# A graph convolution as one region, norms fed bank by bank into the products behind them, and node tables made inside the message stage

## The diff under test

It does the following, with the same results.

1. The weight w2_msg @ w_upd[1] and the row msg_b2 @ w_upd[1] are made once, beside the computation of the flags.
2. `close_statistics`: last averages, root and reciprocal stand at the end of the block that makes the statistics.
3. The convolution on the fast path is one block, `convolve_by_counts`: norm, turn and first product bank by bank; split per bank; in the first spread VectorE finishes each block's sum (self loop, scale, bias, clean) and splits it per block for the second (into `h_t`) while TensorE sums later ones; TensorE starts the first two blocks of the second spread with the 21 of 25 parts that are ready first; in the second spread each bank is turned and multiplied as it is ready. Bias rows are added on VectorE, from rows spread over partitions.
4. Norm and tables of the message layer are at the head of `sum_window_messages`, in the same block: turn and p product bank by bank, q products, then the products of the update layer that need only h. GpSimd waits for the stores of p, SP loads the edges of the first 16 pairs between the stores of p and q, and the engines' loops wait for the stores of q.
5. The last block: mean, product with the combined weight, addition of the node part, relu, second product, addition to x, bank by bank.

```diff
+                pe.transpose(acc[:, BANK:BANK + D], w2_msg[:, :], ident[:, :])
+                pe.matmul(acc[0:1, 2 * BANK:2 * BANK + D], b_cols[:, 4:5], w_upd[:, 1, :], start=True, stop=True).then_inc(upd_turned.h, 1)
                 stream_ones(pe, LAST_BANK, WARM_SHORT)
                 pe.wait_ge(vec.h, vec.at(1))
                 pe.matmul(acc[0:1, 0:4], ones[:, 0:1], odd[:, :], start=True, stop=True).then_inc(sums.h, 1)
+                pe.wait_ge(upd_made.h, upd_made.at(2))
+                pe.matmul(acc[:, 3 * BANK:3 * BANK + D], w2_msg[:, :], w_upd[:, 1, :], start=True, stop=True).then_inc(upd_turned.h, 1)
...
+        def close_statistics(dve, done=0):
+            averages(dve, *banks()[-1][0::2]).then_inc(vec.h, 1)
+            dve.wait_ge(vec.h, vec.at(done + 1))
+            dve.tensor_scalar(rstd[:, :], mv[:, :, 1:2].rearrange("p b a -> p (b a)"), EPS, None, ALU.add).then_inc(vec.h, 1)
+            dve.wait_ge(rooted.h, rooted.at(1))
+            dve.reciprocal(rstd[:, :], std[:, :])
+        def root_of_variance(act):
+            act.wait_ge(vec.h, vec.at(2))
+            act.activation(std[:, :], rstd[:, :], ACT.Sqrt).then_inc(rooted.h, 1)
...
+                    in_turn(((turn, 0), (product, 1)))
+                    for d in range(NB):
+                        if d >= 8:
+                            pe.wait_ge(read_z.h, read_z.at(d - 7))
+                        for b in range(NB):
+                            if d == 0 and b % 4 == 0:
+                                pe.wait_ge(far.h, far.at(b // 4 + 1))
+                            last = add_block(sums_at(d), z_parts, d, b)
+                        last.then_inc(summed_z.h, 1)
+                    held = NB - 4
+                    for d in range(FIRST_TWO):
+                        pe.wait_ge(read_z.h, read_z.at(NB - 6 + d))
+                        for b in range(held):
+                            if d == 0:
+                                pe.wait_ge(far.h, far.at(BANKS + b + 1))
+                            add_block(next_at(d), next_parts, d, b)
+                    for d in range(NB):
+                        if d >= FIRST_TWO:
+                            pe.wait_ge(read_z.h, read_z.at((NB if d >= SPREAD_RING else NB - 6) + (d + 1 - SPREAD_RING if d >= SPREAD_RING else d)))
+                        for b in range(held if d < FIRST_TWO else 0, NB):
+                            if d == 0:
+                                pe.wait_ge(far.h, far.at(BANKS + b + 1))
+                            last = add_block(next_at(d), next_parts, d, b)
+                        last.then_inc(summed_z.h, 1)
+                        if d >= 5 and d % 4 == 1:
+                            turn_y((d - 5) // 4)
+                        if d >= 7 and d % 4 == 3:
+                            product_y((d - 7) // 4)
+                    for k in range(BANKS - 2, BANKS):
+                        turn_y(k)
+                        product_y(k)
...
+                    center(dve)
+                    in_turn(((scale, 0), (less_near, 1), (less_mid, 2)))
+                    dve.wait_ge(mean_done.h, mean_done.at(BANKS))
+                    dve.tensor_tensor(x_nm[:, :, :], x_nm[:, :, :], rows_of(2, NP), ALU.add).then_inc(x_biased.h, 1)
+                    in_steps(NB, ((collect, 0), (add_self, 1), (add_bias, 2), (clean, 3), (next_less_near, 4), (next_less_mid, 5)))
+                    in_steps(NB, ((collect_next, 0), (add_self_next, 1), (scale_next, 2), (add_x_when_made, 0)))
+                    for k in range(BANKS - 3, BANKS):
+                        add_x(k)
+                    close_statistics(dve)
```

```diff
+                    sp.wait_ge(p_out.h, p_out.at(4))
+                    store_p(0, 16)
...
+                    sp.wait_ge(p_out.h, p_out.at(BANKS))
+                    store_p(16, NB)
+                    for q in range(RING):
+                        edges(0, q, False)
+                    sp.wait_ge(far.h, far.at(4))
+                    store_q(0, 16)
+                    sp.wait_ge(far.h, far.at(BANKS))
+                    store_q(16, NB)
+                    sp.wait_ge(q_stored.h, q_stored.at(32))
+                    for q in range(RING):
+                        window(0, q)
...
                 @on(block.gpsimd)
                 def _(pool):
+                    pool.wait_ge(p_stored.h, p_stored.at(32))
...
+                    center(dve)
+                    dve.memset(agg_sum[:, :], 0.0)
+                    dve.wait_ge(mean_done.h, mean_done.at(BANKS))
+                    add_update_bias(dve)
+                    in_turn(((q_whole, 0), (q_less_near, 1), (q_less_mid, 2)))
+                    dve.wait_ge(q_stored.h, q_stored.at(32))
                     steps_of(dve, (windows, 0), (add, 4), (collect, 9))
...
+                    in_turn(((clean, 0), (p_from_psum, 1)))
+                    in_turn(((take_near, 0), (take_mid, 1)))
+                    in_turn(((u_from_psum, 0),))
+                    act.wait_ge(q_stored.h, q_stored.at(32))
                     steps_of(act, (out_of_psum, 0), (relu, 6))
...
+                    stream_ones(pe, LAST_BANK, WARM_SHORT)
+                    in_turn(((turn_norm, 0), (p_product, 1)))
+                    for k, c, w in banks():
+                        bank_read(BANKS + k - TABLE_RING)
+                        node_product(pe, table_bank(BANKS + k), c, w, w_msg_q).then_inc(q_made.h, 1)
+                    for k, c, w in banks():
+                        bank_read(2 * BANKS + k - TABLE_RING)
+                        update_product(pe, table_bank(2 * BANKS + k), c, w).then_inc(u_made.h, 1)
+                    pe.wait_ge(q_out.h, q_out.at(BANKS))
+                    pe.wait_ge(u_out.h, u_out.at(BANKS))
                     stream_ones(pe, T_AT // BANK, WARM_UP)
                     steps_of(pe, (turn_rows, 0), (total, 8), (product, 2), parts=[{"j": j} for j in range(G)])
...
-                for k, c, w in banks():
-                    dve.tensor_tensor(hid_t[:, c:c + w], agg_sum[:, c:c + w], mean_bc[:, c:c + w], ALU.mult).then_inc(first_mm.h, 1)
...
-                    pe.matmul(acc[:, c:c + w], w2_msg[:, :], hid_t[:, c:c + w], start=True, stop=False)
-                    pe.matmul(acc[:, c:c + w], b_rows[0:1, 5, :], cnt_bc[0:1, c:c + w], start=False, stop=True).then_inc(second_mm.h, 1)
...
+                in_turn(((average, 0), (add_nodes, 1), (add_x, 3)))
...
-        first_mm.passed(BANKS)
-        second_mm.passed(BANKS)
-        dense([(w_upd[:, 0, :], h_t), (w_upd[:, 1, :], agg_dst)], b_cols[:, 3:4], w2_upd[:, :], 3, False, store_x)
+                    act.wait_ge(hid_sum.h, hid_sum.at(k + 1))
+                    act.activation(hid_t[:, c:c + w], h_t[:, c:c + w], ACT.Relu, bias=b_cols[:, 3:4]).then_inc(hidden.h, 1)
...
+                stream_ones(pe, LAST_BANK, WARM_PAIR)
+                in_turn(((first, 0), (second, 2)))
```

More of the change, by code:

```diff
@@ L1393, in turn @@
                         o = BANK * (4 + k % 2)
-                        for b in range(w // P):
-                            last = pe.transpose(acc[:, o + b * P:o + b * P + P], n_nm[:, 4 * k + b, :], ident[:, :])
-                        last.then_inc(turned_out.h, 1)
-                    if with_norm and not rooted_before:
-                        stream_ones(pe, LAST_BANK, WARM_SHORT)
-                    in_turn(((turn, 0), (first, 1), (second, 2)) if with_norm else ((first, 0), (second, 1)))
+                        turn_nodes(pe, o, k, w).then_inc(turned_out.h, 1)
+                    stream_ones(pe, LAST_BANK, warm)
+                    in_turn(((turn, 0), (first, 1), (second, 2)))
                 @on(block.scalar)
@@ L1594, in build @@
-        with nc.Block(no_gpsimd_drain=True) as block:
-            @on(block.vector)
-            def _(dve):
-                dve.wait_ge(first_mm.h, first_mm.at(1))
-                dve.tensor_tensor(z_nm, acc[:, 0:NB * H2].rearrange("p (b f) -> p b f", f=H2), dinv_z, ALU.mult)
-            @on(block.tensor)
-            def _(pe):
-                for b in range(NB):
-                    last = pe.matmul(acc[:, b * H2:b * H2 + H2], h_t[:, b * P:b * P + P], w1_g[:, :], start=True, stop=True)
-                last.then_inc(first_mm.h, 1)
@@ new lines, in _ @@
+                    store_table(sp, p_table, p_nm[:, :, :])
+            for s, k in ((p_made, BANKS), (p_out, BANKS), (q_made, BANKS), (q_out, BANKS), (u_made, BANKS), (table_out, 16)):
+                s.passed(k)
+        near = signal("near")
+        left = signal("left")
+        mid = signal("mid")
+        far = signal("far")
+        z_made = signal("z_made")
+        z_scaled = signal("z_scaled")
+        self_added = signal("self_added")
+        biased = signal("biased")
+        y_made = signal("y_made")
@@ L1952, in sum_window_messages @@
                 s.passed(PAIRS)
+            for s in (p_made, p_out, q_made, q_out, u_made, u_out, near, left, mid, far, mean_done, turned_out, cleaned):
+                s.passed(BANKS)
```

(2 more changed lines are left out.)

704 lines of the change are left out of this document (461 added, 243 removed).

## The program it belongs to

```python
h = relu(layernorm(x)); x += relu([h, sum of edge_attr by src and by dst] @ W1 + b1) @ W2 + b2      # layer 0
h = relu(layernorm(x)); x += relu([h, sum of edge_attr by dst] @ W1 + b1) @ W2 + b2                 # layer 1
h = relu(layernorm(x)); x += conv(relu(conv(h, W1, b1)), W2, b2)                                    # layer 2
h = relu(layernorm(x))                                                                              # layer 3
m = relu([h[src], h[dst], edge_attr] @ msg_w1 + msg_b1) @ msg_w2 + msg_b2
x += relu([h, mean of m by dst] @ upd_w1 + upd_b1) @ upd_w2 + upd_b2
```

## Where the time went without the edit

| | |
|---|---|
| executions (median; lowest, highest) | 1602.67 us; 1591.31, 1604.13 |
| the profiled execution | 1599.68 us, its span 1597.9 us |
| granted TensorE clock, mean | 0.942 |
| busy: TensorE, VectorE, ScalarE, GpSimd | 84%, 53%, 34%, 50% |

### Profiler output for the unedited kernel

How to read it: one execution, slowest core, us unless ns; L and a number is a source line. 1 busy time by engine, 2 the same in 40 slices (tenths; PEclk the granted TensorE clock), 3 DMA queues, 4 the chain that set the end, 5 groups by cost and what they waited for, 6 DMA issues and landing times. The chain is left out here.

```text
span 1597.9 us, 32818 instructions
## 1 busy us (share of the span) xinstructions
PE 1340.4 (84%) x9778; PEld 939.5 (59%) x9779; DVE 848.9 (53%) x2558; ACT 543.7 (34%) x1393; POOL 799.9 (50%) x844
## 2 busy tenths in 40 slices
PE   5888888888888878879897986798888888888968
PEld 2555555555555568855596953566666666666633
DVE  4878787777778756645514253244444434344321
ACT  6444444444444489112100012132222222222211
POOL 3777777777777700000000000677777777777710
PEclk9999999999999989989998976899999999999957
DMA  7333334333333267871000001666555555555301
GB/s 232 107 104 102 100 107 147 96 105 105 102 102 105 64 183 243 240 79 42 1 1 2 2 1 59 174 155 152 159 155 142 146 142 134 150 141 143 85 17 40
DMA packets 197417, 174.38 MB, mean 109 GB/s; under 512 B 48268, under 2 KB 169988, under 8 KB 197156
## 3 DMA queue, kind: packets, MB, share of 16 engines
q1 hardware_dynamic: 170662, 118.00, 27.8%
q0 software_dynamic: 26624, 54.79, 12.2%
HBM read 134.54 MB, written 38.16 MB: 108 GB/s over the span
## 5 line engine op out<-in xcount | busy, mean ns | idle before, releaser
L1849 POOL DMA_INDIRECT between<-p_table,src_g x416 | 394.3, 948 | 569.4 <-issue 560.5
L379 PE MATMUL acc<-ones_b 128*128 128x512 bf16 x1671 | 449.6, 393 | 53.9 <-issue 23.4
L752 POOL DMA_INDIRECT rows_by_block<-h_t,mean_bc x312 | 300.3, 962 | 122.8 <-issue 77.1
L379 PEld LDWEIGHTS acc<-ones_b 128*128 128x128 bf16 x1671 | 151.4, 100 | 169.6 <-issue 75.5
L904 PE MATMUL acc<-n_nm 128*128 128x384 bf16 (+1 forms) x832 | 140.8, 291 | 90.3 <-DVE n_nm L804 89.9
L1901 ACT ACTIVATE between<-acc 128x256 f32<-128x256 f32 x208 | 79.8, 384 | 386.5 <-PE acc L1921 377.3
L836 DVE TENSOR_TENSOR between<-between,acc 128x600 f32 x208 | 161.4, 776 | 60.4 <-issue 53.7
L1880 DVE TENSOR_TENSOR between<-acc,between 128x256 f32<-128x256 f32 x208 | 87.9, 423 | 190.6 <-DMA between<-p_table,src_g 148.4
L1946 PE MATMUL acc<-w_msg,between 128*128 128x128 f32 x832 | 186.2, 306 | 0.0
L1932 PEld LDWEIGHTS acc<-between 128*128 128x128 f32 x832 | 130.0, 198 | 95.3 <-issue 70.2
L1932 PE MATMUL acc<-between 128*128 128x24 f32 x832 | 135.6, 244 | 59.8 <-DVE agg_sum L1889 58.4
(11 more groups left out here) (187 smaller groups left out, 1882.1 us busy)
## 6 DMA issues: line engine op xcount, KB each, us to landing
h_t<-rows_by_block SPq DMA_DIRECT2D x73, 387.0 KB, 3.8
between<-in_edge_attr SPq DMA_DIRECT2D x207, 128.0 KB
h_t<-in_edge_attr SPq DMA_DIRECT2D x78, 256.0 KB, 3.2
between<-in_dst SPq DMA_DIRECT2D x51, 288.0 KB
between<-p_table,src_g POOLq DMA_INDIRECT x416
agg_sum<-in_edge_attr SPq DMA_DIRECT2D x25, 256.0 KB
rows_by_block<-h_t,mean_bc POOLq DMA_INDIRECT x312
rows_by_block<-x_nm SPq DMA_DIRECT2D x1, 4644.0 KB, 16.7
```

The source lines that it names most:

```text
L379: pe.matmul(acc[:, bank * BANK:(bank + 1) * BANK].rearrange("p (a n) -> p a n", n=P), ones_b[:, :], ones_b[:, :].rearrange("p (a n) -> p a ...
L752: pool.indirect_dma_start(rows_by_block, bass.IndirectOffsetOnAxis(ap=place_in_table[:, t:t + 1], axis=0), row_group(g)[:, j, :], None).th ...
L1849: pool.indirect_dma_start(got[:, q, j * D:(j + 1) * D], None, p_table, bass.IndirectOffsetOnAxis(ap=src_g[:, n * G + j:n * G + j + 1], axi ...
```

## Forecast, written ahead of the run

GpSimd's gathers (520.8 us) bound the message stage; elsewhere joints were idle or low-clocked. First gather at 933.5 and a 19 us last block end VectorE at 1485.1, 108.9 less; from 1599.7 that gives 1491 us, range 1479 to 1515.

## Timing with the edit

Run time went down by 6.9%.

The changed kernel takes 1488.33 us (median of ten executions, 1486.06 to 1490.85) against 1601.37 (ten, 1591.31 to 1604.13) before: a ratio of 0.931, 95% interval 0.929 to 0.933. The forecast was 1491 us, with a range of 1479 to 1515. The profiled execution has a span of 1487.3 us.

A forecast was written before the change was run, and what follows sets the result against it.

The forecast's parts named there:

- Statistics closed earlier, norm and product by bank: Ahead of and in the convolution: its block starts at 775.0, first spread done at 841.2 us instead of 847.8.
- Between the spreads: VectorE's per-block work hides under TensorE's sums, 42 matmuls cover the drain; gap shrinks from 15.7 to 1 us.
- Second spread: Convolution: 51.7 us plus five banks of turn, wait and product by 2.4, ending at 905.8 us instead of 915.2.
- Behind it and the tables: After the second spread: two banks' work, 6.8 us instead of 33, plus 1.1; tables' block starts at 913.7.
- Gathers first, q later: Message stage: gathers wait for p alone, starting at 933.5 instead of 1006.94; moving q costs nothing, 7 us slack.
- rival of late q: Message stage: at 141 GB/s q lands 17 us later, 10 beyond the slack: 1501 us; chance 0.08.
- rival of held-up gathers: Message stage: saturated DMA engines hold early gathers until q has landed, +22: 1513 us; chance 0.06.
- The end: Last block: 19 us instead of 54.5, with 5 us at low clock and 3 of fill; 17 all high, 30 all low.
- Final block cold: Last block: TensorE stays at the low clock, +11: 1502 us; chance 0.12.
- VectorE bounds the spreads: Spreads: at 0.343 us an operation plus 0.1 signal, a block takes 2.6 us: 1504 us; chance 0.06.
- the loop isn't GpSimd's: Message stage: engines behind set the pace, so the gain is that of TensorE's start, +22: 1513 us; chance 0.04.
- the clock stays low: TensorE at 1.2 GHz through both spreads: 1607 us, plus 1.5 us per pair in the loop; chance 0.02.

The follow-up runs named there:

- first kernel: Changed kernel, with GpSimd's gathers waiting for the stores of q as well as those of p: 1506.05 us, +17.7 against 1488.33.
- tenth: Changed kernel plus the last block's old first half ahead of it, outcome unused, with one-row matmuls: 1517.93 us, +29.6.
- eleventh: Changed kernel plus the last block's old first half ahead of it, outcome unused, without one-row matmuls: 1497.53 us, +9.2.
- the third: Changed kernel, with SyncE issuing q's stores only when the gathers of the 16th pair have landed: 1506.00 us, +17.7.

## Looking back

### Why the prediction was right, and where not

**Statistics closed earlier, norm and product by bank**: 775.0 and 841.2 forecast, 775.04 and 841.0 measured. The first figure was met by luck: the first dense layer's norm starts at 705.20 in this execution and at 704.04 before (700.3 to 705.5 in the other profiles), and from there to N1 it took 69.84 us where the forecast has 70.96; the other profiles have 69.7 to 71.3. In the second, the stream was taken at 4.4 and took 4.98; the bank pace taken at 1.4 was 1.29. The two cancelled.

**Between the spreads**: VectorE's block was taken at 1.2 us in 2.07 and is 1.13. A 64-column operation starts every 0.13 to 0.20 us, though it is 0.22 to 0.28 long. Here the Trainium skill was weighed ("VectorE: DVE Perf Modes", section on the TRN2 errata): the estimate of 0.22 us from that page is what the trace has as the length of one tensor_tensor; in a run the next one starts 0.13 to 0.14 later, so for the sum it would have been too dear. The gap of 1 us was mis-sized, and the wait is another one: the drain is 4.0 us and not 4.5, and the 42 matmuls, begun late, cover all of it. The 0.33 us of idle time are in the middle of them, where TensorE waits for the 21st part, which VectorE finishes 2.1 us after the second spread has begun; the prediction had this part as ready.

**Second spread**: the term of 2.4 us a bank was mis-sized, and so was the wait of 0.9 in it, which is 0.42; turn and product together are 2.14. The prediction took it as a wait for the newest block's own reduction and scalings. It is an older block that is turned: VectorE scales the bank's last block only after it has collected the sum that TensorE has just ended. Turning one block later removed the wait.

**Behind it and the tables**: 7.9 forecast, 8.1 measured. From the norm of the tables to the first gather 19.8 were forecast and 21.2 measured: the landing of p's second store was taken at 4.6 and took 6.1. As the stage began 1.3 us early, the first gather met the forecast to 0.1 us. That is luck, not precision.

**Gathers first, q later**: the wait for p alone is worth 20.2 us (first kernel), q's slack was 11.2 us where 7 were forecast: the first addition came at 962.3 and not at 963 to 966, and the 33rd gather at 974.7 and not 973.6, less the 1.2 us from an addition to the gather that it frees, which the forecast left out. (In the rival of late q, 5.7 MB at 267 GB/s are 21 us and not 23, which would have made it 1503.) The rival of held-up gathers: the first four took 1.34, 1.48, 1.08 and 1.11 us instead of 0.94, in all 1.3 us beside 229 GB/s of loads and stores, and were not held. By the rule of the Trainium skill ("DMA: Bandwidth & Descriptors", section "Queues, rings and completion order") the engines take turns between queues with work. The trace agrees in so far as GpSimd's issues went on beside the backlog, at this price of 1.3 us.

**From first gather to last block**: 532.6 forecast, 535.3 measured. 1.5 of it are the gathers, 1.0 the way past the general path (5.04 us of idle time ahead of the last block's first row, 4.04 in the earlier trace rows). That way varies by execution: 4.11 to 5.18 in the experiments.

**The end**: 19 forecast, 14.4 measured, the largest miss. The low clock was as taken (low until some 1472), and cost about 2.0. Mis-sized were the products and the fill. The 17 us at the high clock throughout are seven banks of 2.0 and 3 of fill, but the seventh bank is a quarter of one (and seven at 4.15 with that fill would be 32 at the low clock, not 30), and the pace is 1.75 and not 2.0, as I had added the records' durations (1.02 and 1.05) where their starts lie 0.86 and 0.89 apart: 6.25 x 1.75 = 10.9 instead of 14. The fill was 1.5 and not 3. Together these are the 4.6 us. *Final block cold* did not come, and the tenth and eleventh kernels show why: alternating one-row matmuls held the clock down, and they are gone.

**The rivals** *VectorE bounds the spreads*, *q too late*, *the loop isn't GpSimd's* and *the clock stays low* are refuted by 0.94 us of waiting in each block, by the third, by the first kernel, and by the 1.00 of both spreads.

In sum the part up to the first gather was 0.0 off by compensation, the message stage 2.8 long, the end 4.6 short: 1.9 us early on the profile's axis, and the median 2.7 below the forecast.

### What to carry to other kernels

Add up starts, not durations: where operations of one engine overlap, the rows' durations are here 0.1 to 0.2 us each too long, and the largest miss, the pace of the last block, came in part from that. An engine that waits a little for a partner which serves it in a fixed order (collect the newest, then finish the oldest) is cured by asking one step later; here the cure was worth 0.61 us where 0.42 of idle time were shown. Where one engine paces a long stage, ask first what its first instruction waits for; the rest has a slack that the ring's depth gives and that can be estimated before (7 us forecast, 11.2 measured).

### What was not expected of the hardware

- One-row matmuls, alternating with full ones in unbroken work, go with a clock that falls from 1.00 (the update products, which begin at 931.5, slow down at 940) or stays at 0.50 (25.6 us in the added block), where full products alone raised it. With one such pair in each bank of a dense layer it stayed at 1.00.
- A stream of 12 matmuls ahead of a block lasts 4.05 to 5.30 us, and without it the first two or three banks' own work raises the clock: it earned nothing measurable ahead of the convolution and cost 2.1 us ahead of the tables. In the one execution seen with a stream of 3 ahead of the convolution, norm to first spread took 11.2 us, against 12.7 with none.
- VectorE's 512-column multiplication took 1.2 us beside GpSimd's and 0.65 alone.
- The median gather was 944, 947 or 952 ns, by execution, which moves this kernel by up to 3.2 us.
